# A flag's maximum over a matrix's upper halves: three accumulating tensor-scalar maxima in place of six tensor-tensor maxima and a reduction

**Profile.** How to read it: one execution, slowest core, us unless ns; L and a number is a source line. 1 busy time by engine, 2 the same in 40 slices (tenths; PEclk the granted TensorE clock), 3 DMA queues, 4 the chain that set the end, 5 groups by cost and what they waited for, 6 DMA issues and landing times.

```text
span 63.1 us, 1083 instructions; the slowest of 8 cores (60.8 to 63.1 us)
## 1 busy us (share of the span) xinstructions
PE 44.5 (70%) x294; PEld 25.6 (41%) x294; DVE 48.0 (76%) x132; ACT 38.1 (60%) x84; POOL 26.6 (42%) x53
## 2 busy tenths in 40 slices
PE   0300298039999996699999999998999999950000
PEld 0300163027689894342944444643464433410000
DVE  1750000989987999979879999979899999799910
ACT  0800297699421699969921897898589865913000
POOL 5877800000008196968618688800960000293000
PEclk9999999999999999999999999999999999999955
DMA  0789999999999995157952773620000000004462
GB/s 0 156 275 240 289 270 317 296 376 278 247 313 313 305 380 234 47 130 214 300 187 35 222 214 77 206 70 0 0 0 0 0 0 0 0 5 165 183 261 82
DMA packets 2523, 10.55 MB, mean 167 GB/s; under 512 B 429, under 2 KB 429, under 8 KB 2130
## 3 DMA queue, kind: packets, MB, share of 16 engines
q1 hardware_dynamic: 1872, 7.87, 40.0%
q0 software_dynamic: 640, 2.59, 14.0%
q10 hardware_dynamic: 2, 0.00, 0.0%
HBM read 9.96 MB, written 1.05 MB: 174 GB/s over the span
## 4 chain that ended last, share of the span: by engine, by line
DVE 37%; DMA 25%; PE 23%; issue 8%; ACT 1%; SPq 1%; DVEq 0%
DMA scan<-adj_scan 15%; DMA late_in<-nodes,index 9%; PE psum L317 8%; DVE heaviest L688 6%; PE psum L338 6%; DVE x_bn L646 6%; PE psum L357 4%; DVE hi_max L683 3%; DVE o_bn L795 3%; PE psum L379 3%; DVE x L790 2%; DVE support L663 2%; DVE x_lin L657 2%; DVE index L748 2%; DVE res L820 1%
## 5 line engine op out<-in xcount | busy, mean ns | idle before, releaser
L317 PE MATMUL psum<-ones,ident 128*128 128x256 f16 x64 | 12.0, 357 | 4.6 <-DMA scan<-adj_scan 4.6
L338 PE MATMUL psum<-wq,xqT 128*128 128x512 f16 x48 | 11.7, 379 | 1.0 <-DVE wq L773 1.0
L688 DVE TENSOR_REDUCE heaviest<-scan 128x10 f32<-128x1280 uint32 (+3 forms) x4 | 5.8, 1481 | 6.9 <-DMA scan<-adj_scan 6.9
L317 PEld LDWEIGHTS psum<-ones,ident 128*128 128x128 f16 x64 | 7.7, 125 | 7.4 <-DMA scan<-adj_scan 4.6
L357 PE MATMUL psum<-support,lo 128*128 128x512 f16 x32 | 10.0, 379 | 0.3
L357 PE MATMUL psum<-support,hi 128*128 128x512 f16 x32 | 9.9, 381 | 0.3 <-DVE support L663 0.3
L519 ACT ACTIVATE sr<-psum,sc 128x512 uint16<-128x512 f32 x12 | 8.1, 685 | 2.1 <-PE psum L338 1.4
L947 POOL DMA_INDIRECT late_in<-nodes,index x6 | 7.1, 1190 | 3.3 <-DVE index L748 1.9
L935 POOL TENSOR_SCALAR zq<-x_in,x_lin 128x512 uint8<-128x512 f32 x4 | 3.0, 771 | 12.6 <-DVE x_lin L657 12.6
L525 ACT ACTIVATE scan_sink<-scan 128x128 bf16<-128x128 uint32 x16 | 4.7, 296 | 5.0 <-DMA scan<-adj_scan 5.0
L338 PEld LDWEIGHTS psum<-wq,xqT 128*128 128x128 f16 x48 | 4.2, 97 | 6.3 <-ACT xqT L511 1.8
(11 more groups left out here) (107 smaller groups left out, 79.8 us busy)
## 6 DMA issues: line engine op xcount, KB each, us to landing
scan<-adj_scan SPq DMA_DIRECT2D x2, 1024.0 KB, 11.9
scan<-adj_scan SPq DMA_DIRECT2D x2, 768.0 KB, 14.5
w_sb<-weight SPq DMA_DIRECT2D x2, 512.0 KB, 11.2
x_in<-own_x SPq DMA_DIRECT2D x2, 512.0 KB, 12.9
adj_in<-own_adj SPq DMA_DIRECT2D x1, 1024.0 KB, 21.3
out<-res SPq DMA_DIRECT2D x4, 256.0 KB, 2.4
late_in<-nodes,index POOLq DMA_INDIRECT x8, 4.2
par_row<-scalars ACTq DMA_DIRECT2D x1, 0.0 KB
```

Of the source, the lines that this page charges most:

```text
L317: pe.matmul(keep_ps, ident[:, :], ones[:, :].bitcast(F16), start=True, stop=True)
L338: mm = pe.matmul(psum[:, I_BANK + i % 2, :], xqT[:, p % 2, i % 2 * FT + c, :], wq[:, c, :], start=(c == 0), stop=(c == FT - 1))
L688: return mark(dve.tensor_reduce(heaviest[:, tiles], scan_words[:, tiles, :], AX.X, ALU.max))
```

**Timings so far.**

| what | value |
|---|---|
| time, median of 3 runs | 65.24 us (64.97 to 65.71) |
| the profiled execution | 64.9 us, span of its slowest core 63.1 us |
| spans of the eight cores | 63.1, 60.8, 60.8, 63.0, 61.1, 62.9, 63.0, 61.3 us |
| busy on the slowest core | VectorE 48.0 us (76%), PE 44.5 (70%), ScalarE 38.1 (60%), GpSimd 26.6 (42%) |
| the chain that ended last | VectorE 37%, DMA 25%, PE 23%, issue 8% |
| the four maxima with gathered pairs (L683) | 2.0 us busy, mean 511 ns |
| ScalarE, last product scaled | from 51.88 us, 0.69 us long |
| idle before the tenth tile's statistics, cores 3 and 6 | none shown |

**Computes.**

```python
def reference(x, adj, adj_scaling_factor, weight, wgt_alpha, act_alpha, act_alpha2, ...):
    h = jnp.maximum(_layernorm(x, axis=-1), 0.0)                 # x is 4096 x 512, adj is 4096 x 4096
    xq = jnp.round(jnp.minimum(h / act_alpha, 1.0) * 15) / 15 * act_alpha
    wd = (weight - mean) / std / wgt_alpha
    weight_q = jnp.round(jnp.abs(jnp.clip(wd, -1, 1)) * 7) / 7 * jnp.sign(wd) * wgt_alpha
    support = jax.nn.relu(xq @ weight_q)
    support_q = act_quant(support, act_alpha2)                   # 15 levels, as xq
    x = x + (adj / adj_scaling_factor) @ support_q * adj_scaling_factor
    h = jnp.maximum(_layernorm(x, axis=-1), 0.0)
    # attention over the pairs; an entry (i, j) is masked unless adj[i, j] == 1; the diagonal always stays
    return x + attention_factor @ h
```

**Change tried.** The flag's maximum over `hi` was taken in steps: own pairs 0 and 1 against each other, the two halves of that, then the pairs 2 to 5 one by one into `hi_max`, and a reduction of `hi_max` along its 512 columns into one number per partition. Now three tensor-scalar instructions go over pairs 0 and 1 (2048 columns), 2 and 3 (1024), 4 and 5 (1024); each takes the maximum of every element with 0, writes it to a buffer that nothing reads, and leaves the maximum of its columns in a column of `extremes` through `accum_out`. The first stands where the first own maximum stood; the second and third replace the four of the gathered pairs, and `lower_halves(4)` and `row_sum(0)` stand between them.

```diff
--- before.py
+++ after.py
@@ -55,6 +55,7 @@
 LANES = 32
 TURNS = P // LANES
 RING = 6
+MAXIMA = ((0, 2), (2, 4), (4, 6))
 NO_NODE = N + 4
 ABOVE_BY_ACT = 2
 
@@ -179,7 +180,7 @@
     scan_sink = sb("scan_sink", [P, PARTS * SCAN, PART // 2], BF16)
     hi, lo = sb("hi", [P, G * ROWS + SLOTS * PART], F16), sb("lo", [P, G * ROWS + SLOTS * PART], F16)
     hi_bits = hi[:, :].bitcast(U16)
-    own_max, hi_max = sb("own_max", [P, 2 * ROWS], U16), sb("hi_max", [P, ROWS], U16)
+    hi_seen = sb("hi_seen", [P, G * ROWS + SLOTS * PART], U16)
     w_sb, w_int, w_seen = sb("w_sb", [P, FT, F]), sb("w_int", [P, FT, F], I8), sb("w_seen", [P, 4, 2 * F])
     par_row, par = sb("par_row", [1, 4]), sb("par", [P, 4])
     zq = sb("zq", [P, RING, F], F16)
@@ -214,7 +215,7 @@
     no_node, filled = sb("no_node", [1, 2 * TURNS * FILLED], F16), sb("filled", [LANES, FILLED, TURNS])
     in_lane = sb("in_lane", [P, PARTS, SCAN, LANES], F16)
     index = sb("index", [P, SLOTS], U32)
-    extremes, amax, over = sb("extremes", [P, 5]), sb("amax", [P, 1]), sb("over", [P, 1])
+    extremes, amax, over = sb("extremes", [P, 4 + len(MAXIMA)]), sb("amax", [P, 1]), sb("over", [P, 1])
 
     par_landed, par_spread = sem("par_landed"), sem("par_spread")
     w_landed, x_landed = [sem(f"w_landed{h}") for h in range(2)], [sem(f"x_landed{h}") for h in range(2)]
@@ -231,7 +232,7 @@
     sd_ready, coefs_ready = sem("sd_ready"), sem("coefs_ready")
     turned, xqT_ready, product_ready = sem("turned"), sem("xqT_ready"), sem("product")
     sr_ready, support_ready = sem("sr_ready"), sem("support_ready")
-    hi_ready, lo_ready, own_max_taken, max_taken = sem("hi_ready"), sem("lo_ready"), sem("own_max"), sem("max_taken")
+    hi_ready, lo_ready, max_taken = sem("hi_ready"), sem("lo_ready"), sem("max_taken")
     counts_ready, base_ready, base_read = sem("counts"), sem("base"), sem("base_read")
     nodes_ready, lanes_ready, index_made, index_ready = sem("nodes"), sem("lanes"), sem("index_made"), sem("index_ready")
     over_ready, over_summed = sem("over_ready"), sem("over_summed")
@@ -668,19 +669,12 @@
             dve.scalar_tensor_tensor(out=pair_of(lo, p), in0=adj_of(p), scalar=ADJ_SCALE, in1=pair_of(hi, p),
                                      op0=ALU.mult, op1=ALU.subtract).then_inc(lo_ready, 1)
 
-        def maximum_of_own():
-            dve.wait_ge(hi_ready, 2)
-            dve.tensor_tensor(own_max[:, :], hi_bits[:, columns_of(0)], hi_bits[:, columns_of(1)],
-                              ALU.max).then_inc(own_max_taken, 1)
-
-        def maximum_of_own_halves():
-            dve.wait_ge(own_max_taken, 1)
-            dve.tensor_tensor(hi_max[:, :], own_max[:, 0:ROWS], own_max[:, ROWS:], ALU.max).then_inc(max_taken, 1)
-
-        def maximum(p):
-            dve.wait_ge(hi_ready, p + 1)
-            dve.wait_ge(max_taken, p - 1)
-            dve.tensor_tensor(hi_max[:, :], hi_max[:, :], hi_bits[:, columns_of(p)], ALU.max).then_inc(max_taken, 1)
+        def maximum(n):
+            first, end = MAXIMA[n]
+            pairs = slice(columns_of(first).start, columns_of(end - 1).stop)
+            dve.wait_ge(hi_ready, end)
+            dve.tensor_scalar(hi_seen[:, pairs], hi_bits[:, pairs], 0.0, None, ALU.max, ALU.max,
+                              accum_out=extremes[:, 4 + n:5 + n]).then_inc(max_taken, 1)
 
         def sweep(c):
             tiles = slice(PIECES[c][0], PIECES[c][0] + BY_DVE[c])
@@ -776,8 +770,7 @@
         def over_one():
             dve.wait_ge(base_read, 2)
             dve.wait_ge(coef_set, 1)
-            dve.wait_ge(max_taken, TILES // 2 - 1)
-            step(dve.tensor_reduce(extremes[:, 2:3], hi_max[:, :], AX.X, ALU.max))
+            dve.wait_ge(max_taken, len(MAXIMA))
             step(dve.tensor_reduce(amax[:, :], extremes[:, :], AX.X, ALU.max))
             dve.tensor_scalar(over[:, :], amax[:, :], ONE_BITS, None, ALU.is_ge).then_inc(over_ready, 1)
 
@@ -875,13 +868,12 @@
         lower_halves(1)
         coefficients(3)
         statistics(8)
-        maximum_of_own()
+        maximum(0)
         statistics(9)
         aggregate(8)
         lower_halves(2)
         aggregate(9)
         lower_halves(3)
-        maximum_of_own_halves()
         statistics(10)
         bound_support(2)
         coefficients(4)
@@ -890,12 +882,10 @@
         aggregate(11)
         bound_support(3)
         coefficients(5)
+        maximum(1)
+        lower_halves(4)
+        row_sum(0)
         maximum(2)
-        maximum(3)
-        lower_halves(4)
-        maximum(4)
-        row_sum(0)
-        maximum(5)
         lower_halves(5)
         over_one()
         row_statistics(0)
@@ -984,8 +974,8 @@
         done(pool.tensor_scalar(step_part[:, :], par[:, 2:3], 1.0 / ACT_LEVELS, None, ALU.mult))
         done(pool.tensor_scalar(sc[:, 4:5], par[:, 1:2], par[:, 2:3], rpar[:, 3:4], ALU.mult, ALU.mult))
         done(pool.tensor_scalar(sc[:, 5:6], rpar[:, 0:1], par[:, 0:1], par[:, 3:4], ALU.mult, ALU.mult))
-        done(pool.tensor_scalar(extremes[:, 3:4], par[:, 2:3], LEAST_STEP, ONE_BITS, ALU.is_lt, ALU.mult))
-        done(pool.tensor_scalar(extremes[:, 4:5], par[:, 2:3], LARGEST_STEP, ONE_BITS, ALU.is_gt, ALU.mult))
+        done(pool.tensor_scalar(extremes[:, 2:3], par[:, 2:3], LEAST_STEP, ONE_BITS, ALU.is_lt, ALU.mult))
+        done(pool.tensor_scalar(extremes[:, 3:4], par[:, 2:3], LARGEST_STEP, ONE_BITS, ALU.is_gt, ALU.mult))
         done(pool.tensor_scalar(act_coef, rpar[:, 2:3], ACT_LEVELS, None, ALU.mult))
         done(pool.tensor_scalar(sc[:, 2:3], rpar[:, 1:2], WGT_LEVELS, None, ALU.mult))
         hold()
```

**Outcome.** Run time went up by 1.0%.

The changed kernel took 65.61 us (median of 20 runs, 65.03 to 66.27), the kernel before in the same comparison 65.59 us (20 runs, 64.39 to 66.54). In some executions of either kernel the cores of one die run at a lower granted clock and the time is longer, so ratios and mean spans are here taken over the other executions alone, medians over all. The ratio is 1.010 with a 95% interval of 1.005 to 1.015. The forecast was 65.7 us, 64.6 to 66.3.

The account below looks back on a forecast made before the run. VectorE, busy nearly without a gap in the second half, was taken as the bound: 4.7 us of maxima for 4.15, +0.75 us before the last statistics and -0.2 after, so 65.24 + 0.5 = 65.7 us, range 64.6 to 66.3.

Parts of the forecast that it names:

- The pace of the form: VectorE's accumulating maxima: fold columns at the reduction's pace, 2048 in 2.29 us; held likelier, three in four.
- The work added in front: VectorE before the statistics of the last gathered tiles: the first accumulating maximum adds 0.75 us.
- cores 3 and 6: Cores as long as core 0, said to lack its 0.47 us gather wait that hides part of the added work.
- What came back behind: VectorE after the last gathered statistics: two accumulating maxima of 1.2 us each replace 2.64 us, a change of -0.2 us.
- the read of the accumulator: Short read after each accumulating instruction on VectorE, priced at 0.08 us against 0.08 us of overlap.
- The sum: Slowest core's end: +0.75 us before the last statistics and -0.2 after, so some 0.5 us later.
- The case for the other side: VectorE's maxima at two columns per cycle or more: 2.6 us instead of 4.15, giving 64.5 us.
- Removed prices: VectorE's old maxima and reduction, start to start: 4.15 us, 1.51 before and 2.64 after the last gathered statistics.

**Why the prediction was right, and where its sum was not.**

The main cause of the outcome: the first accumulating maximum holds VectorE for 2.20 us from its start to the next instruction's, where two tensor-tensor maxima took 1.16 and 0.35 us. It stands in the stretch from VectorE's `lo` of pair 1 to its support of pair 3. That stretch took 7.9 to 8.5 us (mean 8.10) before and takes 8.61 us on every core now, all of it VectorE's own work. The two later maxima give 0.31 us back in the stretch that follows, up to the support of pair 5, and from there to the last result VectorE waits 0.05 us more for TensorE (0.32 us for 0.27). The net is 0.25 us of 65, the same in two profiles of each kernel: from that `lo` to the end of the last result 23.79 us against 23.54, as means of the eight cores. With the first maximum's columns halved, and nothing else changed, the first stretch fell from 8.61 to 8.02 us and the whole to 23.17; with the first maximum alone in the new form the whole took 24.10.

Point by point:

- **The pace of the form was right.** That it folds columns as slowly as a reduction, 2048 in 2.29 us, was taken as three in four likely. Measured: 2.27 us for 2048 columns and 1.21 for 1024. The page "VectorE: DVE Perf Modes" of the Trainium skill, in its perf-mode tier table, has `tensor_reduce` at one element per cycle whatever the type; the 2.29 us agree, and the accumulating tensor-scalar keeps that same pace in this trace.
- **The work added in front was right, what it costs was not.** The prediction added 0.75 us in front of the statistics of the last gathered tiles; VectorE's own work there grew by 0.69 us (2.20 less 1.51). But that stretch was not VectorE's alone in the kernel before: on three of eight cores it was 7.9 us, on the other five 0.2 to 0.6 us longer, with gaps in front of the statistics of the last two gathered tiles. So the mean rose by 0.51 us only. The prediction took cores 3 and 6 as having nothing that hides. That holds for core 3 (7.93 to 8.61 us, +0.68); on core 6 it was 8.09 us, with a gap of under 0.2 us before the last tile's statistics, too short for the timeline to name what ended it.
- **What came back behind was undersized.** The two later maxima were forecast at 2.4 us for 2.64, a gain of 0.2 us. From start to start they take 2.27 us, and 0.31 us came back: the read of the accumulator, priced at 0.08 us each time, adds nothing, as the next instruction starts together with it (both at 40.15 us in the timeline of the changed kernel). The gain nearly used up what there was: the last support started 0.47 us after ScalarE's last product before and 0.10 us after it now.
- **The sum.** Forecast +0.5 us; by the traces +0.25, half of it. That the time came out at 65.61 us beside a forecast of 65.7 is in part luck: the forecast was built on 65.24 us for the kernel before, which took 65.59 us in the comparison itself, so the medians are 0.02 us apart. By the ratio the time rose by 1.0% (0.5 to 1.5%), 0.65 us, a little more than forecast. This is not a confirmation of the 0.5: compared with itself the kernel before came out 0.6% apart (interval 0.2 to 1.0%), and the changed kernel measured again was at 1.004 (0.997 to 1.010). What the first comparison shows beyond 0.25 us lies outside the stretch that the change touches, and no run ties it to the change: from the last result to the end of the span it took 3.36 and 3.09 us in the two profiles of the changed kernel, and 2.80 and 3.58 in those of the kernel before. Where that scatter comes from stays open.
- **A mean over cores is not the slowest core.** The 0.25 us is a mean, and the time goes by the slowest core. On the slowest core of each profile VectorE took 23.95 and 23.50 us before, and 23.79 and 23.78 after, a difference of -0.16 us in the first pair of profiles and +0.28 in the second.
- **The case for the other side was too generous.** A cheaper form was to give back 0.45 us behind and 0.3 in front, 64.5 us. With all maxima left out, the stretch up to the support of pair 5 gave 0.37 and the one in front nothing: it stayed at 8.10 us, with waits of 0.82 and 0.67 us for gathers on one core. VectorE is 76% busy, yet all 4.15 us of its maxima are worth 0.25 us of its way to the last result (23.54 to 23.29), and the cores' mean span fell by the same 0.25 us (62.24 to 61.99). The time came out at 0.994 (0.987 to 1.001), which by itself does not rule the forecast 64.5 us out.
- **Removed prices were partly waits.** The first own maximum was counted at 1.16 us. Placed behind GpSimd's quantising instead of beside it, the same instruction took 0.68 us instead of 1.24. Of the four maxima with gathered pairs the one beside a quantising took 0.81 us and the others 0.41. That the change also removes such waits made it cheaper than the paces say: its three instructions take 2.20, 1.14 and 1.13 us from start to start, 4.47 in all, for the 4.15 us that went.

With only the last two maxima changed VectorE's way to the last result fell by 0.31 us, to 23.23, while the time came out 0.7% over the kernel before (0.0 to 1.4%) and the cores' mean span level with it (62.27 us for 62.24). This contradiction is of the size of the one between two equal kernels and was not resolved further.

**What to carry to other kernels.**

An engine that is busy without a gap is not yet the bound: ask what would be waited for next if its work were shorter. Here the same stretch of VectorE, looked at on every core and not only on the slowest, ran from 7.9 to 8.5 us, and so betrayed a floor set by gathers at or above VectorE's own 7.9. Fusing a reduction into an elementwise instruction saves instructions and not columns; count the columns at the pace of the fused form. And where a change is worth less than half a per cent, repeat the kernel before under another name: the cuts of the trace agreed to 0.01 us where the times of equal kernels differed by 0.6%. Between the two stands the mean of the cores' spans over several executions. It differed by 0.06 us for the equal kernels, and gave +0.55 and -0.25 us where the traces gave +0.56 (first maximum alone in the new form) and -0.25 (no maxima); with the last two maxima alone in the new form it gave +0.03 where they gave -0.31. These rest on 2 to 10 executions each, with standard errors of up to 0.2 us.

**What the runs showed of the hardware.**

- A tensor-scalar with an accumulator on 16-bit columns, both in SBUF, takes 1.04 ns a column (2.27 us for 2048, 1.20 to 1.21 for 1024), where the plain form took 0.42 us for 1024. The read of the accumulator, recorded with 0.08 us, delays nothing.
- A tensor-tensor maximum of two SBUF inputs over 1024 columns took 0.68 us alone and 1.24 us when it began 0.1 us after a GpSimd tensor-scalar of 0.77 us; over 512 columns it took 0.41 us, and 0.81 where a GpSimd quantising ran beside it. The accumulating form is not slowed so: 1024 columns took 1.20 us when it began at 38.22 us, 0.1 us after such a GpSimd instruction (first row below, from the kernel with the first maximum halved), and 1.21 us at 47.87 us in the changed kernel with GpSimd idle. In the changed kernel the first one began at 37.95 us, 0.1 us after the second row below. GpSimd's instruction took its usual 0.77 us both times.

```profile
38.13 0.77 POOL L927 TENSOR_SCALAR zq<-late_in,x_lin 128x512 uint8<-128x512 f32 x1
```

```profile
37.88 0.77 POOL L925 TENSOR_SCALAR zq<-late_in,x_lin 128x512 uint8<-128x512 f32 x1
```

"SBUF — State Buffer" of the Trainium skill, in the section "Who interferes with whom", says that a VectorE instruction with two SBUF inputs contends with a GpSimd instruction that reads SBUF, and that the tensor-scalar form with an accumulator does not take the shared ports. These runs agree with both.
